# The last unit of a gated graph network in two chunks with its sums in PSUM, and the first adjacency products begun on adj's first half

**Profiler page.** The page is one execution under the profiler, slowest core; times in us unless marked ns, Lnnn a source line. Parts: engine busy times, 40 slices in busy tenths (PEclk is TensorE's granted clock), DMA queues, the critical chain, the costliest instruction groups (busy, mean ns, idle before and its releaser), DMA issues.

```text
span 940.9 us, 11675 instructions
## 1 busy us (share of the span) xinstructions
PE 925.7 (98%) x4098; PEld 766.7 (81%) x4098; DVE 814.3 (87%) x1366; ACT 471.8 (50%) x794; POOL 30.9 (3%) x37
## 2 busy tenths in 40 slices
PE   9999999999999999999999999999999999999994
PEld 7888888888888888888888888888888888888883
DVE  6888899888998889978898888988889888898877
ACT  5544555455544554455445554555445544554443
POOL 2000000000000000000000000000000000000005
PEclk9999999999999999999999999999999999999997
DMA  6321232223222321233113412242123321231111
GB/s 203 89 68 45 54 81 89 68 68 80 52 89 67 97 59 45 89 86 92 45 45 99 121 48 45 46 132 89 45 45 83 117 67 45 65 92 45 45 36 54
DMA packets 67360, 68.90 MB, mean 73 GB/s; under 512 B 5264, under 2 KB 62608, under 8 KB 67344
## 3 DMA queue, kind: packets, MB, share of 16 engines
q1 hardware_dynamic: 67184, 68.70, 26.6%
q0 software_dynamic: 160, 0.01, 0.0%
HBM read 19.40 MB, written 8.39 MB: 30 GB/s over the span
## 4 chain that ended last, share of the span: by engine, by line
PE 97%; POOL 1%; DMA 1%; issue 1%; DVE 1%; ACT 0%; POOLq 0%; SPq 0%; DVEq 0%
PE bank L415 32%; PE bank L413 32%; PE bank L414 32%; DMA adj_in<-in_adj_dram 1%; PE bank L449 0%; POOL hT L404 0%; POOL x_mixed L401 0%; DVE rh_lo L855 0%; POOL rstd L389 0%; POOLq L101 0%; DVE y L827 0%; DVE bank L847 0%; ACT r_sb L595 0%; ACT z_sb L607 0%; DVE rh L851 0%
## 5 line engine op out<-in xcount | busy, mean ns | idle before, releaser
L547 ACT CAST aT_hi<-bank 128x512 fp32r<-128x512 f32 x96 | 56.5, 589 | 198.7 <-PE bank L415 198.7
L413 PE MATMUL bank<-adjT_hi,nat_hi 128*128 128x512 f32 x384 | 149.5, 389 | 0.0
L415 PE MATMUL bank<-adjT_hi,nat_lo 128*128 128x512 f32 x384 | 149.4, 389 | 0.0
L414 PE MATMUL bank<-adjT_lo,nat_hi 128*128 128x512 f32 x384 | 149.4, 389 | 0.0
L847 DVE TENSOR_TENSOR bank<-bank,u_sb 128x512 f32<-128x512 f32 x96 | 66.7, 699 | 80.8 <-PE bank L415 78.5
L575 ACT ACTIVATE v_sb<-bank,bias 128x512 f32<-128x512 f32 x96 | 66.2, 690 | 80.0 <-PE bank L415 80.0
L728 DVE STREAM_TRANSPOSE h_blocks<-hT 128x512 f32<-128x512 f32 x94 | 101.7, 1082 | 0.0
L595 ACT ACTIVATE r_sb<-bank,bias 128x512 f32<-128x512 f32 x96 | 65.7, 689 | 56.0 <-DVE bank L847 56.0
L582 ACT COPY u_sb<-bank 128x512 f32<-128x512 f32 x96 | 56.3, 588 | 71.9 <-PE bank L415 71.9
L413 PEld LDWEIGHTS bank<-adjT_hi,nat_hi 128*128 128x128 f32 x384 | 72.1, 188 | 15.0
L414 PEld LDWEIGHTS bank<-adjT_lo,nat_hi 128*128 128x128 f32 x384 | 72.1, 188 | 15.0
(11 more groups left out here) (99 smaller groups left out, 1920.2 us busy)
## 6 DMA issues: line engine op xcount, KB each, us to landing
nat<-h_blocks SPq DMA_DIRECT2D x188, 128.0 KB, 2.7
x_in<-in_x_dram SPq DMA_DIRECT2D x16, 512.0 KB, 4.1
x_res<-x_in SPq DMA_DIRECT2D x16, 512.0 KB, 3.8
x_mixed<-in_x_dram SPq DMA_DIRECT2D x15, 512.0 KB, 3.8
hT<-x_blocks SPq DMA_DIRECT2D x60, 128.0 KB, 2.8
out_dram<-y SPq DMA_DIRECT2D x15, 512.0 KB, 4.6
adj_in<-in_adj_dram SPq DMA_DIRECT2D x2, 512.0 KB, 5.1
change<-in_L_gnn_u_w_dram SPq DMA_DIRECT2D x2, 256.0 KB, 7.8
```

The costliest lines, as they stand in the source:

```text
L413: nc.tensor.matmul(bank[:, :], w_hi, m_hi, start=first, stop=False)
L414: nc.tensor.matmul(bank[:, :], w_hi, m_lo, start=False, stop=False)
L415: return nc.tensor.matmul(bank[:, :], w_lo, m_hi, start=False, stop=last)
L547: nc.scalar.copy(aT_hi[:, j, :], ra_bank[j][:, :]).then_inc(a_hi_ready, 1)
```

**Starting point.**

| | us |
|---|---|
| device time, median of 3 runs | 946.05 |
| the runs | 943.43, 946.05, 1040.26 |
| the profiled execution's own time | 942.71 |
| its span | 940.9 |
| TensorE busy in the span | 925.7 (98%) |
| VectorE, ScalarE, GpSimd busy | 814.3, 471.8, 30.9 |
| mean granted TensorE clock | 0.993 |

**Task.**

```python
h = x                                          # x (16, 512, 256), adj (512, 512), all float32
for _ in range(3):
    a = einsum('nm,bmd->bnd', adj, h)
    av = concatenate([a, a], axis=-1)          # in_mat and out_mat are both adj
    z = sigmoid(av @ w3_w.T + w3_b + h @ u3_w.T + u3_b)
    r = sigmoid(av @ w4_w.T + w4_b + h @ u3_w.T + u3_b)
    v = tanh(av @ w5_w.T + w5_b + (r * h) @ u5_w.T + u5_b)
    h = (1 - z) * h + z * v
y = x + h
out = (y - mean(y, -1)) / sqrt(var(y, -1) + 1e-5)
```

**Change tried.** At the end: the last unit's candidate is computed in two chunks of 256 nodes (`weigh_chunk`), chunk 0 into the v banks and chunk 1 into the ra banks. The x of the last two graphs is brought transposed (`move_last_x`) and added to the state ahead of the gating (`add_x`), so that h + x comes directly from the gating. For chunk 0 VectorE forms the whole sum, which TensorE transposes; for chunk 1 TensorE adds (h + x) and z*(v - h) in PSUM by products with the identity. Statistics and normalisation read PSUM; ScalarE normalises two of the four tiles and issues their store, VectorE the other two. GpSimd keeps only the inverse deviation. The residual of the last graph but one is part of its update, its statistics read nat, and ScalarE scales and shifts it in one operation each.

At the start: ten warm-ups, on a tile that VectorE clears, replace fourteen on the identity. The transposes of x follow adj's first half, the high products of tiles 0 and 1 run ahead of the wait for adj's second half, and the low ones follow its transposes. ScalarE copies hT, which VectorE did, and u5 is prepared ahead of w3 and w5.

```diff
-    WARM_UPS = 14
+    WARM_UPS = 10
...
+        warm = sb("warm", [P, P])
...
+        CHUNKS = 2
+        WIDE = N // CHUNKS
+        CHUNK_TILES = NT // CHUNKS
+        chunk_bank = [v_bank, ra_bank]
+        tile_bank = u_bank + z_bank
         PREP = [("adj", 0, 4), ("adj", 1, 5), ("adj", 2, 6), ("adj", 3, 7),
-                ("u3", 0, 4), ("w4", 0, 5), ("w3", 0, 6), ("w5", 0, 7), ("u5", 0, 2)]
+                ("u3", 0, 4), ("w4", 0, 5), ("u5", 0, 2), ("w3", 0, 6), ("w5", 0, 7)]
         SPLIT = {what: q + 1 for q, (what, i, bank) in enumerate(PREP)}
...
+        def last_row(s, t):
+            h_row = nat[s][:, :].rearrange("p (a t x) -> p t a x", a=QUADS, t=NT)[:, t]
+            parts = nat[s][:, :].rearrange("p (a t d i) -> p t d a i", a=QUADS, t=NT, d=DT)[:, t]
+            return h_row, parts, y[s][:, t, :].rearrange("p (d a i) -> p d a i", d=DT, a=QUADS)
+        def last_tile(t):
+            return tile_bank[t][:, 0:D]
...
+            def move_last_x(p, s):
+                sp.wait_ge(x_blocks_ready, part(p, 1, 1))
+                for q in range(QUADS):
+                    sp.dma_start(xT[s][:, :, q * P:(q + 1) * P],
+                                 x_blocks[s][q * QUAD:(q + 1) * QUAD, :].rearrange("i (a d n) -> i a d n",
+                                                                                  a=QUADS, d=DT)
+                                 ).then_inc(xT_moved[s], 16)
...
-            def residual(p, s):
-                pool.wait_ge(y_stored[s], stored(p))
-                pool.wait_ge(x_kept[s], 16 * p + 16)
-                pool.wait_ge(nat_moved[s], moved(p, LAST_STEP + s))
-                for t in range(NT):
-                    nc.gpsimd.tensor_tensor(*residual_rows(s, t), ALU.add).then_inc(y_summed, 1)
...
-            residual(p, 0)
-            for j in range(HALVES):
-                pool.wait_ge(z_ready, half(p, UNITS - 1, j))
-                nc.gpsimd.tensor_tensor(old_product[:, j, :], z_sb[:, j, :], hT[1][:, j, :],
-                                        ALU.mult).then_inc(old_product_ready, 1)
-                pool.wait_ge(old_product_ready, j + 1)
-                nc.gpsimd.tensor_tensor(hT[1][:, j, :], hT[1][:, j, :], old_product[:, j, :],
-                                        ALU.subtract).then_inc(old_part_ready, 1)
             for s in range(SLOTS):
-                inverse_deviation(p, s)
+                inverse_deviation(PAIRS - 1, s)
...
+            def weigh_chunk(c, w, j, m_hi, m_lo, first, last):
+                columns = slice(c * WIDE, (c + 1) * WIDE)
+                out = chunk_bank[c][j][:, 0:WIDE]
+                for d in range(DT):
+                    cols = slice(j * P, (j + 1) * P)
+                    done = product(out, wT_hi[w][:, d, cols], wT_lo[w][:, d, cols], m_hi[:, d, columns],
+                                   m_lo[:, d, columns], first and d == 0, last and d == DT - 1)
+                return done
+            def last_candidate(p):
+                k = UNITS - 1
+                pe.wait_ge(v_ready, half(p, k - 1, 1))
+                for c in range(CHUNKS):
+                    if c == 1:
+                        pe.wait_ge(r_ready, half(p, k, 1))
+                    for j in range(HALVES):
+                        weigh_chunk(c, "w5", j, aT_hi, aT_lo, True, False)
+                    if c == 0:
+                        pe.wait_ge(rh_lo_ready, half(p, k, 1))
+                    for j in range(HALVES):
+                        weigh_chunk(c, "u5", j, rh_hi, rh_lo, False, True).then_inc(last_v_done, 1)
+            def last_rows(p):
+                pe.wait_ge(u_copied, half(p, UNITS - 1, 1))
+                for j in range(HALVES):
+                    pe.wait_ge(last_h_ready, j + 1)
+                    for t in range(CHUNK_TILES):
+                        done = nc.tensor.transpose(last_tile(t)[:, j * P:(j + 1) * P],
+                                                   hT[1][:, j, t * P:(t + 1) * P], ident[:, :])
+                        if j == 1:
+                            done.then_inc(last_transposed, 1)
+                pe.wait_ge(xh_ready[1], HALVES)
+                pe.wait_ge(z_ready, half(p, UNITS - 1, 1))
+                for j in range(HALVES):
+                    for t in range(CHUNK_TILES, NT):
+                        nc.tensor.matmul(last_tile(t)[:, j * P:(j + 1) * P], xT[1][:, j, t * P:(t + 1) * P],
+                                         ident[:, :], start=j == 0, stop=False)
+                for j in range(HALVES):
+                    pe.wait_ge(last_gated, HALVES + j + 1)
+                    for t in range(CHUNK_TILES, NT):
+                        done = nc.tensor.matmul(last_tile(t)[:, j * P:(j + 1) * P],
+                                                change[:, j, t * P:(t + 1) * P], ident[:, :],
+                                                start=False, stop=j == 1)
+                        if j == 1:
+                            done.then_inc(last_transposed, 1)
+            def first_rows(n, t, j):
+                return n[0][:, t * D + j * P:t * D + (j + 1) * P]
+            def first_high(t):
+                pe.wait_ge(prep_hi, t + 1)
+                pe.wait_ge(nat_hi_ready, half(0, 0, t // (NT // HALVES)))
+                for j in range(HALVES):
+                    nc.tensor.matmul(ra_bank[j][:, :], first_rows(nat_hi, t, j), adjT_hi[:, t, :],
+                                     start=t == 0, stop=False)
+            def first_low(t, j):
+                pe.wait_ge(prep_lo, t + 1)
+                nc.tensor.matmul(ra_bank[j][:, :], first_rows(nat_hi, t, j), adjT_lo[:, t, :],
+                                 start=False, stop=False)
+                pe.wait_ge(nat_lo_ready, half(0, 0, t // (NT // HALVES)))
+                return nc.tensor.matmul(ra_bank[j][:, :], first_rows(nat_lo, t, j), adjT_hi[:, t, :],
+                                        start=False, stop=t == NT - 1)
+            def adjacency(p, k, j):
...
+            pe.wait_ge(warm_ready, 1)
+            for _ in range(WARM_UPS):
+                nc.tensor.matmul(v_bank[0][:, 0:P], warm[:, :], warm[:, :])
             pe.wait_ge(ident_ready, 1)
...
+            pe.wait_ge(adj_loaded[0], 16)
+            for q in range(NT // HALVES):
                 prepare(q)
+            pe.wait_ge(x_loaded[0], 16)
             for j in range(HALVES):
-                adjacency(0, 0, j, first=True)
+                for t in range(NT):
+                    done = nc.tensor.transpose(u_bank[j][:, t * P:(t + 1) * P],
+                                               x_in[0][:, t, j * P:(j + 1) * P], ident[:, :])
+                done.then_inc(x_transposed, 1)
+            for t in range(NT // HALVES):
+                first_high(t)
+            pe.wait_ge(adj_loaded[1], 16)
+            for q in range(NT // HALVES, NT):
+                prepare(q)
+            for t in range(NT // HALVES):
+                for j in range(HALVES):
+                    first_low(t, j)
+            for t in range(NT // HALVES, NT):
+                first_high(t)
+            for j in range(HALVES):
+                for t in range(NT // HALVES, NT):
+                    done = first_low(t, j)
+                done.then_inc(a_done, 1)
             for q in range(NT, len(PREP)):
...
                 if last:
...
+                    last_rows(p)
...
                     new_rows(0, 0)
-                if what == "u3":
                     for j in range(HALVES):
                         act.wait_ge(x_transposed, j + 1)
                         nc.scalar.copy(hT_hi[0][:, j, :], u_bank[j][:, :]).then_inc(h_hi_ready, 1)
+                if what == "u3":
+                    for j in range(HALVES):
+                        nc.scalar.copy(hT[0][:, j, :], u_bank[j][:, :]).then_inc(first_hT_ready, 1)
                     a_high(0, 0, 0)
                     a_high(0, 0, 1)
...
+                def last_candidate(p):
+                    for c in range(CHUNKS):
+                        columns = slice(c * WIDE, (c + 1) * WIDE)
+                        for j in range(HALVES):
+                            act.wait_ge(last_v_done, HALVES * c + j + 1)
+                            nc.scalar.activation(v_sb[:, j, columns], chunk_bank[c][j][:, 0:WIDE], ACT.Tanh,
+                                                 bias=bias[:, 2, j:j + 1]).then_inc(last_v_ready, 1)
...
+            p = PAIRS - 1
+            act.wait_ge(y_stored[0], stored(p))
+            act.wait_ge(nat_moved[0], moved(p, LAST_STEP))
+            act.wait_ge(shift_ready[0], 1)
             for t in range(NT):
-                nc.scalar.activation(y[0][:, t, :], y[0][:, t, :], ACT.Identity,
-                                     bias=minus_mean[:, t:t + 1]).then_inc(last_y_centred, 1)
-            act.wait_ge(rstd_ready, once(PAIRS - 1, 0))
-            for t in range(NT):
-                act.wait_ge(last_y_centred, t + 1)
-                done = nc.scalar.mul(y[0][:, t, :], y[0][:, t, :], rstd[0][:, t:t + 1])
```

(170 more changed lines are left out.)

50 lines of the change are left out of this document (5 added, 45 removed).

**After the run.** The kernel needs nearly the same time, 0.47% less.

The changed kernel takes 938.57 us (median of 7 runs, 938.09 to 939.09) against 943.36 us for the kernel before (median of 7 runs). The ratio is 0.9953, interval 0.9944 to 0.9962: 4.4 us faster, with the interval from 3.6 to 5.3 us. One run of before, 1040.26 us, was disturbed and is not compared. The profiled execution of the changed kernel took 939.09 us with a span of 936.2 us.

The account below looks back on a forecast made before the run. TensorE, busy 98% of the span, was taken to bound the kernel. Tail 4.5 us and start 0.3 us, about 5 off 943.5 to 946, gave 939.5 us, 8 in 10 between 936 and 944.

Parts of the forecast that it names:

- two products and two subtractions: Last unit: GpSimd's two products and two subtractions carry the chain from 923.4 to 929.0 us, and the change removes them.
- rh_lo and the z sum: Last unit, VectorE: 1 us gained on these two steps; rh_lo took 2.38 us for two while GpSimd ran beside it.
- The sum, about 5 us: Whole kernel: 943.5 to 946 us less about 5 gives 939.5 us.
- 4.5 us were forecast for the tail: Behind the last products: gain 4.5 us, between 2.5 and 6, of the 15 us behind TensorE's last product.
- The 0.3 us for the start: Kernel start: four products may run ahead of adj's second half; gain 0.3 us, between -0.5 and 0.8.
- The narrow products: Last unit, TensorE: 48 narrow products at 0.12 to 0.19 us each, 5.8 to 9.1 us, ending at 926 to 929.
- The gating: Last unit, VectorE: twelve 128x256 operations, an estimated 0.35 to 0.4 us each.
- The store: Kernel end: normalisation split over two engines; last store at about 933.5 us instead of 937.5.
- The way to slower: Start: clock falls before adj arrives, 24 first products at half rate, 5.5 us lost, narrow products weight-load bound: 948 us.

**Why the prediction was right, and which of its terms were not.**

- **The main cause.** The gain is in the last 29 us, which became 24.6: with the new tail and the old start the kernel took 939.02 us, and its tail 24.59. VectorE carries the chain there, and the largest cost that the change takes off it is GpSimd's tensor work beside it. Before, four steps of VectorE ran beside GpSimd: rh_lo, the low part of r*h (two operations, 2.38 us), the variance with eps (1.09), the first product with z (1.76) and the first gating sum (1.57). With GpSimd's work given to VectorE in the kernel before they took 1.46, 0.17, 0.69 and 0.68 us, 3.8 us less in all. That kernel took 940.61 us against 942.78 (ratio 0.9977, 0.9967 to 0.9986), and its tail 26.69 us instead of 28.97: 2.28 of the 4.39 us, because VectorE then had two gating operations and four residuals more to do. About 1.3 of these 2.28 us are GpSimd's by the rows; the other 1.0 us comes from the last gating sum, which that kernel also moved ahead of the first residual, so that the second transposes came in time. The order alone was not tried.
- **GpSimd did not carry the chain itself.** The prediction had its two products and two subtractions on the chain from 923.4 to 929.0 us. But VectorE never waited for them: the first subtraction ended at 926.08 us and the sum that needs it began at 927.96; the second ended at 928.98 and its sum began at 931.44. The last inverse deviation, on GpSimd, then waited for VectorE's variance until 935.71 us. GpSimd cost time by slowing VectorE. The prediction counted that for rh_lo and the z sum only; the 2.9 us by which the three later steps were stretched were not in it. That the total came out all the same is in part luck. A 128x512 product took 1.30 us on GpSimd and 0.69 us on VectorE, so the work was also slow where it stood. The Trainium skill, "GPSIMD Engine Reference", section "When to use GPSIMD", puts two-input elementwise work on VectorE and GpSimd at about twice its time; this trace agrees (1.9 times).
- **The other 2.1 us** come from the rest of the new tail as a whole. With the last candidate's products 512 wide instead of 256 the tail was 26.71 us in the profile, 2.13 us more; with TensorE then kept at work by short fillers it was 25.42 us. The overlap of the chunks is thus worth 0.84 us, and the clock 1.29 us in that one execution, in which it fell. The medians of the wide kernel without and with fillers, 939.02 and 938.91 us, do not show the 1.29 us, and neither is clear of the changed kernel's 938.57 us. The second chunk's sum in PSUM, undone by itself, made the tail 0.97 us longer (939.47 us). The sums in PSUM are products with the identity, and eight records of them took 1.06 us at 2.4 GHz and 1.92 us at 1.2 GHz. These parts overlap and do not add up to the whole. The changed kernel also has the last gating operations ahead of the last statistics; what that order gives in it was not measured apart.
- **The sum, about 5 us, came out** (4.4 us by the ratio, 4.7 us in the spans): 4.5 us were forecast for the tail and 4.39 measured. The 0.3 us for the start met 0.31 us in the one pair of profiles, which is luck: the point where the last unit begins moves by over 1 us between executions of like kernels (911.05 to 912.29 us with the new start), and the ratios with and without the new start, 0.9953 and 0.9959, do not differ beyond their intervals.
- **1 us from rh_lo and the z sum was about right**: rh_lo ended 10.09 us into the tail before and 9.17 after, 0.92 us. That GpSimd's sums beside it were the reason was shown in part: put back beside the new rh_lo they lengthened one of two operations from 0.69 to 1.07 us and the tail by 0.32 us. The Trainium skill, "SBUF — State Buffer", section "SBUF: two separate sides", has VectorE operations with two SBUF inputs take turns with GpSimd at a shared pair of ports; the 1.23 us that each took beside GpSimd, against 0.69 us alone, fits this.
- **The narrow products were at the low end of the estimate**, 0.120 us each where 0.12 to 0.19 was allowed: the weight load of 0.19 us does not set their spacing. They ended at about 925.5 us, where 926 to 929 was forecast.
- **The gating was counted wrong.** Twelve operations of 0.35 to 0.4 us were forecast; there are ten (six for the first chunk, four for the second), 0.42 us each, and a dependent pair starts 0.52 us apart. The two errors nearly cancel.
- **The clock of the tail was missing from the sum.** It was 0.50 from 929 us on in the kernel before, and four transposes took 1.12 us; with the change it stayed at 1.00 until 934 us. What this gave apart from the rest was not measured. The clock was named only as a danger at the start, where the granted clock was 1.00 in every stretch of both traces.
- **The store gave something back.** The last store was issued 4.87 us earlier, counted from the tail's start, but the end came only 4.39 us earlier. The half that ScalarE issues landed in 2.7 us, where the two on SyncE's queue took 2.2. That the queue is the reason was not tried.
- **The way to slower did not occur**: no first product ran at half rate. The new order can cover the arrival of adj's second half. It came at 8.10 us in the profile of before and at 9.04 us in that of the new tail with the old start; the new order has its four products until about 8.9 us, which would cover most of such a delay; no time shows it.

**What to carry to other kernels.**

At the end of a kernel nothing overlaps any more, and a second engine that takes over a step there can slow the one that carries the chain: look not only at whether its result was waited for, but at how long the operations beside it take with it and without it. Look too at the order of the carrier's own operations, as one that waits for another engine holds up one behind it that is ready. If TensorE is to help behind the last large product, with transposes or sums by the identity, read its granted clock there; fillers longer than the gap kept the clock up and shortened nothing (a tail of 26.85 us against 26.71, a median of 940.48 us), and short ones saved 1.29 us in the profile but showed no gain in the median. The last unit is worth cutting in chunks only as far as the engine behind it, here VectorE, was waiting.

**What the runs showed of the hardware.**

- fp32r products 256 columns wide started 0.120 us apart and those 512 wide 0.227 us, although each brings its own weight load of 0.19 us: halving the width cost 6%.
- VectorE beside GpSimd's two-input operations: a 128x4 operation took 1.09 us instead of 0.17, 128x512 ones took 1.23, 1.57 and 1.76 us instead of 0.68 to 0.69.
- In one execution the granted clock fell from 1.00 to 0.50 after TensorE had been idle twice for about 1 us, with two transposes between, and stayed there while TensorE was at work for the next 3 us; eight records of products with the identity then took 1.92 us instead of 1.06.
- A product of plain float32 shows as two records: ten products of the zero tile are x20.
